# All engine orders, PSUM homes and the split of elementwise work drawn anew, in a two-block attention kernel on one core

## The diff under test

The same products and elementwise steps are computed. The list of every engine is put in another order, and the `*_PS` tables are drawn to fit. `h_norm(0)` stands before the statistics of images 5, 6 and 7 in DVE's list, after them before. `val_copy` of images 0, 1, 2, 3, 4 and 6 moves from DVE to ACT, `x1T_low` of 0, 1, 3 and 4 from DVE to POOL; DVE takes on net one more each of `normal_probs`, `h_low`, `x1_plus_bias` and `m_copy`, two more of `v_copy`, and one less of `pT_copy`. The filler products (`turn_over`) after the first eleven go from 8 to 3. The diff, cut to the homes of four steps, the stores, some steps of POOL and ACT, and the first parts of the lists of DVE and PE:

```diff
-        GATHER_PS = [1, 3, 4, 7, 3]
-        U_PS = [6, 5, 4, 0, 5, 6, 1, 7]
-        S_PS = [2, 7, 2, 7, 3, 0, 3, 1]
-        VAL_PS = [1, 4, 5, 3, 1, 0, 5, 1]
...
+        GATHER_PS = [1, 2, 5, 2, 0]
+        U_PS = [4, 6, 1, 5, 7, 1, 7, 0]
+        S_PS = [7, 3, 2, 6, 4, 2, 0, 5]
+        VAL_PS = [4, 2, 2, 6, 0, 7, 4, 7]
...
             sp.wait_ge(y_ready, 1)
             store(0)
             sp.wait_ge(y_ready, 2)
+            store(2)
+            sp.wait_ge(y_ready, 3)
             store(4)
-            sp.wait_ge(y_ready, 3)
-            store(2)
             sp.wait_ge(y_ready, 4)
+            store(3)
+            sp.wait_ge(y_ready, 5)
             store(7)
-            sp.wait_ge(y_ready, 5)
-            store(1)
             sp.wait_ge(y_ready, 6)
             store(6)
             sp.wait_ge(y_ready, 7)
             store(5)
             sp.wait_ge(y_ready, 8)
-            store(3)
+            store(1)
...
+            def x1T_low(b):
+                pool.tensor_tensor(x1T_lo[:, b, :], x1T[:, b, :], x1T_hi[:, b, :].bitcast(F32),
+                                   ALU.subtract).then_inc(x1T_lo_ready, 1)
...
             set_rstd(3)
-            pool.wait_ge(s_inv_ready, 1)
-            normal_probs(0)
-            pool.wait_ge(h_hi_ready, 2)
-            h_low(5)
-            h_low(3)
-            pool.wait_ge(h_hi_ready, 3)
-            h_low(4)
+            pool.wait_ge(s_inv_ready, 2)
...
-            normal_probs(1)
-            pool.wait_ge(x1T_ready, 1)
-            x1_plus_bias(0)
-            pool.wait_ge(s_inv_ready, 3)
-            normal_probs(4)
+            pool.wait_ge(h_hi_ready, 4)
+            h_low(5)
             pool.wait_ge(h_hi_ready, 5)
             h_low(7)
+            pool.wait_ge(x1T_hi_ready_act, 1)
+            x1T_low(0)
+            pool.wait_ge(h_hi_ready, 6)
...
                 act.activation(hT_hi[:, b, :], hT[:, b, :], ACT.Copy).then_inc(h_hi_ready, 1)
 
             def val_copy(b):
-                act.activation(vals[:, b, :, :], pairs(VAL_PS[b]), ACT.Copy).then_inc(val_ready_act, 1)
+                act.activation(vals[:, b, :, :], pairs(VAL_PS[b]), ACT.Copy).then_inc(val_ready, 1)
...
+            act.wait_ge(h_ready, 3)
+            h_high(2)
             act.wait_ge(h_ready, 4)
             h_high(3)
-            h_high(5)
-            act.wait_ge(h_ready, 5)
-            h_high(4)
-            act.wait_ge(h_ready, 6)
-            h_high(2)
-            act.wait_ge(val_done, 3)
-            val_copy(5)
+            act.wait_ge(val_done, 1)
+            val_copy(0)
             act.wait_ge(smax_ready, 2)
             s_exp(1)
             act.wait_ge(u_done, 3)
             u_high(2)
+            act.wait_ge(val_done, 3)
+            val_copy(1)
+            val_copy(3)
             act.wait_ge(u_done, 4)
-            u_high(5)
+            u_high(3)
+            act.wait_ge(pT_done, 1)
+            pT_copy(0)
+            act.wait_ge(h_ready, 5)
+            h_high(4)
+            act.wait_ge(h_ready, 6)
+            h_high(5)
+            act.wait_ge(val_done, 5)
+            val_copy(4)
+            val_copy(2)
+            act.wait_ge(h_ready, 7)
+            h_high(7)
...
+            def s_max(b):
+                dve.tensor_reduce(neg_smax[:, b, :], full(S_PS[b]), AX_X, ALU.max, negate=True).then_inc(smax_ready, 1)
+
+            def h_low(b):
+                dve.tensor_tensor(hT_lo[:, b, :], hT[:, b, :], hT_hi[:, b, :].bitcast(F32),
+                                  ALU.subtract).then_inc(h_lo_ready_dve, 1)
+
...
+            def normal_probs(b):
+                dve.tensor_tensor(probs[:, b, :, :], probs[:, b, :, :], s_inv[:, b, :].unsqueeze(2).to_broadcast([P, J, L]),
+                                  ALU.mult).then_inc(pn_ready_dve, 1)
...
-            def val_copy(b):
-                dve.tensor_copy(vals[:, b, :, :], pairs(VAL_PS[b])).then_inc(val_ready_dve, 1)
...
-            def x1T_low(b):
-                dve.tensor_tensor(x1T_lo[:, b, :], x1T[:, b, :], x1T_hi[:, b, :].bitcast(F32),
-                                  ALU.subtract).then_inc(x1T_lo_ready_dve, 1)
...
-                                  ALU.mult).then_inc(pn_ready_dve, 1)
 
             def y_sum(b):
                 dve.scalar_tensor_tensor(out=y_all[:, b, :], in0=wide(Y_PS[b]), scalar=sig[:, :], in1=y_all[:, b, :],
@@ -734,306 +738,307 @@
             spread_stats(0)
             dve.wait_ge(x_in[1], 16)
             channel_stats(1)
+            dve.wait_ge(stats_ready, 2)
+            spread_stats(1)
+            dve.wait_ge(sig_plus, 1)
+            sigmoid()
+            dve.wait_ge(gather_done, 1)
+            group_stats(0)
             dve.wait_ge(x_in[2], 16)
             channel_stats(2)
-            dve.wait_ge(stats_ready, 2)
-            spread_stats(1)
-            dve.wait_ge(gather_done, 1)
-            group_stats(0)
+            dve.wait_ge(mv_ready, 1)
+            add_eps(0)
+            dve.wait_ge(gather_done, 2)
+            group_stats(1)
             dve.wait_ge(x_in[3], 16)
             channel_stats(3)
-            dve.wait_ge(mv_ready, 1)
-            add_eps(0)
-            dve.wait_ge(stats_ready, 4)
-            spread_stats(2)
+            dve.wait_ge(mv_ready, 2)
+            add_eps(1)
             dve.wait_ge(x_in[4], 16)
             channel_stats(4)
+            dve.wait_ge(rstd_ready, 1)
+            set_scales(0)
+            dve.wait_ge(a_bias_done, 1)
+            a_bias_copy()
+            dve.wait_ge(scales_ready, 1)
+            h_norm(0)
+            dve.wait_ge(rstd_ready, 2)
+            set_scales(1)
+            spread_stats(2)
+            dve.wait_ge(scales_ready, 2)
+            h_norm(1)
+            dve.wait_ge(x_in[6], 16)
+            channel_stats(6)
             dve.wait_ge(x_in[5], 16)
             channel_stats(5)
-            dve.wait_ge(rstd_ready, 1)
-            set_scales(0)
             dve.wait_ge(x_in[7], 16)
             channel_stats(7)
-            dve.wait_ge(scales_ready, 1)
-            h_norm(0)
-            dve.wait_ge(a_bias_done, 1)
-            a_bias_copy()
-            dve.wait_ge(gather_done, 2)
-            group_stats(1)
-            sigmoid()
+            dve.wait_ge(stats_ready, 7)
             spread_stats(3)
-            dve.wait_ge(mv_ready, 2)
-            add_eps(1)
             dve.wait_ge(gather_done, 3)
             group_stats(2)
-            dve.wait_ge(x_in[6], 16)
-            channel_stats(6)
+            dve.wait_ge(stats_ready, 8)
+            spread_stats(4)
             dve.wait_ge(mv_ready, 3)
             add_eps(2)
-            dve.wait_ge(stats_ready, 8)
-            spread_stats(4)
+            dve.wait_ge(s_done, 1)
+            s_max(0)
+            dve.wait_ge(rstd_ready, 3)
+            set_scales(2)
+            dve.wait_ge(gather_done, 5)
+            group_stats(3)
+            dve.wait_ge(scales_ready, 3)
+            h_norm(2)
+            h_norm(3)
+            dve.wait_ge(s_done, 2)
+            s_max(1)
+            dve.wait_ge(h_hi_ready, 1)
+            h_low(2)
+            dve.wait_ge(h_hi_ready, 2)
+            h_low(3)
+            dve.wait_ge(v_bias_done, 1)
+            v_bias_sum()
+            s_recip(0)
+            add_eps(3)
+            dve.wait_ge(s_inv_ready, 1)
+            normal_probs(0)
+            dve.wait_ge(probs_ready, 2)
+            s_recip(1)
+            group_stats(4)
+            dve.wait_ge(rstd_ready, 4)
+            set_scales(3)
             dve.wait_ge(y_bias_done, 1)
             y_bias_scaled()
-            group_stats(3)
-            dve.wait_ge(val_done, 1)
-            val_copy(0)
-            dve.wait_ge(rstd_ready, 2)
-            set_scales(1)
-            dve.wait_ge(mv_ready, 4)
-            add_eps(3)
-            dve.wait_ge(scales_ready, 2)
-            h_norm(1)
-            add_beta()
-            dve.wait_ge(s_done, 1)
-            s_max(0)
-            dve.wait_ge(rstd_ready, 4)
-            set_scales(3)
-            set_scales(2)
-            dve.wait_ge(scales_ready, 3)
+            dve.wait_ge(scales_ready, 4)
+            h_norm(4)
+            add_eps(4)
             h_norm(5)
-            dve.wait_ge(scales_ready, 4)
-            h_norm(3)
-            dve.wait_ge(val_done, 2)
-            val_copy(1)
-            h_norm(4)
-            group_stats(4)
-            dve.wait_ge(probs_ready, 1)
-            s_recip(0)
-            dve.wait_ge(v_bias_done, 1)
-            v_bias_sum()
-            h_norm(2)
-            dve.wait_ge(mv_ready, 5)
-            add_eps(4)
-            dve.wait_ge(s_done, 2)
-            s_max(1)
-            dve.wait_ge(h_hi_ready, 4)
-            h_low(2)
-            dve.wait_ge(val_done, 5)
-            val_copy(2)
-            val_copy(4)
-            dve.wait_ge(pT_done, 1)
-            pT_copy(0)
-            dve.wait_ge(val_done, 6)
-            val_copy(3)
-            dve.wait_ge(probs_ready, 2)
-            s_recip(1)
-            dve.wait_ge(u_hi_ready, 1)
```

(431 more changed lines are left out.)

700 lines of the change are left out of this document (232 added, 468 removed).

## The computation

```python
# block 0
h = group_norm(x, 32 groups) * gn_scale + gn_bias
q, k, v = h @ wq + bq, h @ wk + bk, h @ wv + bv
attn = softmax(q @ k.T * 128 ** -0.5)            # 256 x 256 for each image
x1 = (attn @ v) @ wo + bo + x
# block 1: linear attention, 8 heads of 16
q, k, v = split(x1 @ w_qkv + b_qkv)
q = softmax(q, over the 16 channels of a head)
k = softmax(k, over the 256 tokens)
y = x1 + ((q @ (k.T @ v)) @ w_out + b_out) * sigmoid(gamma) + beta
```

## The kernel as it stood

| | before |
|---|---|
| device time, median of 3 (lowest to highest) | 61.57 us (61.06 to 61.93) |
| profiled execution: its own time / span | 62.16 us / 60.3 us |
| granted TensorE clock, share of full speed | 1.00 |
| PE busy (matmul) | 54.2 us, 90% |
| DVE busy | 53.4 us, 89% |
| ACT busy | 36.9 us, 61% |
| POOL busy | 34.6 us, 57% |
| chain that ended last | PE 44%, DVE 38%, DMA 7% |

### Its profile

The page is one execution under the profiler, slowest core; times in us unless marked ns, Lnnn a source line. Parts: engine busy times, 40 slices in busy tenths (PEclk is TensorE's granted clock), DMA queues, the critical chain, the costliest instruction groups (busy, mean ns, idle before and its releaser), DMA issues.

```text
span 60.3 us, 1137 instructions
## 1 busy us (share of the span) xinstructions
PE 54.2 (90%) x365; PEld 49.4 (82%) x365; DVE 53.4 (89%) x172; ACT 36.9 (61%) x119; POOL 34.6 (57%) x59
## 2 busy tenths in 40 slices
PE   4999959799899999998799999999999999999800
PEld 4969939599599999885799999997988989999500
DVE  3367769999999999999999999999999999999920
ACT  1713006069577099998453799996729999954100
POOL 4885308724999400999070967499589209870000
PEclk9999999999999999999999999999999999999999
DMA  0689710000000000000000000000202000000383
GB/s 0 190 259 290 238 70 0 0 0 0 5 0 11 0 0 0 0 5 0 0 0 0 0 0 11 0 0 0 87 0 87 0 0 0 0 0 16 127 268 126
DMA packets 2742, 2.70 MB, mean 45 GB/s; under 512 B 304, under 2 KB 2608, under 8 KB 2736
## 3 DMA queue, kind: packets, MB, share of 16 engines
q1 hardware_dynamic: 2592, 2.49, 12.8%
q10 hardware_dynamic: 144, 0.14, 0.7%
HBM read 1.58 MB, written 1.05 MB: 44 GB/s over the span
## 4 chain that ended last, share of the span: by engine, by line
PE 44%; DVE 38%; DMA 7%; SPq 5%; issue 1%
PE bank L1100 7%; DMA xT_all<-in_x 7%; PE bank L1121 6%; PE bank L1045 5%; DVE neg_smax L648 5%; SPq L169 5%; PE bank L1105 5%; DVE hT L628 4%; PE bank L1046 4%; PE bank L1047 4%; PE bank L1094 4%; PE bank L1129 4%; DVE vals L642 3%; PE bank L1116 3%; DVE y_all L724 3%; PE bank L1126 3%
## 5 line engine op out<-in xcount | busy, mean ns | idle before, releaser
L256 POOL TENSOR_TENSOR probs<-probs,s_inv 128x512 f32<-128x512 f32 x7 | 7.8, 1115 | 4.9 <-DVE s_inv L651 4.9
L394 ACT ACTIVATE probs<-bank,neg_smax 128x256 f32<-128x256 f32 x16 | 7.4, 473 | 3.4 <-DVE neg_smax L648 3.3
L1100 PE MATMUL bank<-probsT,vals 128*128 128x256 f32 x32 | 8.2, 384 | 0.0
L271 POOL TENSOR_TENSOR q<-q,q_max 128x256 f32<-128x256 f32 x7 | 4.3, 623 | 5.6 <-DVE q_max L692 5.5
L1045 PE MATMUL bank<-x1T_hi,w_hi 128*128 128x256 f32 x16 | 5.8, 362 | 0.6 <-DVE x1T_lo L676 0.6
L1100 PEld LDWEIGHTS bank<-probsT,vals 128*128 128x128 f32 x32 | 5.6, 189 | 0.6
L602 DVE BATCH_NORM_STATS2 stats<-xT_all 128x6 f32<-128x256 f32 x8 | 3.2, 406 | 2.8 <-DMA xT_all<-in_x 2.8
L267 POOL TENSOR_TENSOR q<-q,q_inv 128x256 f32<-128x256 f32 x8 | 4.9, 621 | 1.1 <-DVE q_inv L702 1.0
L648 DVE TENSOR_REDUCE neg_smax<-bank 128x2 f32<-128x512 f32 x8 | 5.4, 680 | 0.0
L250 POOL TENSOR_TENSOR rstd<-mv,neg_half 128x2 f32<-128x2 f32 (+1 forms) x5 | 3.4, 676 | 3.4 <-DVE mv L620 3.4
L264 POOL TENSOR_TENSOR y_all<-x1T,y_bias 128x256 f32<-128x256 f32 x6 | 3.8, 631 | 2.4 <-DVE x1T L669 2.3
(11 more groups left out here) (118 smaller groups left out, 179.3 us busy)
## 6 DMA issues: line engine op xcount, KB each, us to landing
xT_all<-in_x SPq DMA_DIRECT2D x8, 128.0 KB, 3.2
out_y<-y_all SPq DMA_DIRECT2D x8, 128.0 KB, 1.8
one_s<-in_w_one SPq DMA_DIRECT2D x1, 256.0 KB, 4.0
qk_s<-in_w_qk ACTq DMA_DIRECT2D x1, 134.0 KB, 2.8
vo_s<-in_w_vo SPq DMA_DIRECT2D x1, 128.0 KB, 3.9
```

Of the source, the lines that this page charges most:

```text
L256: pool.tensor_tensor(probs[:, b, :, :], probs[:, b, :, :], s_inv[:, b, :].unsqueeze(2).to_broadcast([P, J, L]), ALU.mult).then_inc(pn_read ...
L394: e = act.activation(probs[:, b, j, :], full(S_PS[b])[:, j, :], ACT.Exp, bias=neg_smax[:, b, j:j + 1], accum_out=s_sum[:, b, j:j + 1])
L1100: m = pe.matmul(wide(ATT_PS[b]), vals[:, b, k, :], probsT[:, b, k, :], start=(k == 0), stop=(k == J - 1))
```

## Expected

The prediction took DVE to bound the kernel from about 8 to 29 us, then PE. Start 1.3 us plus idle 0.8 us, less new waits 0.7 us, gave 1.4 us gained: 60.2 us, range 58.8 to 61.6.

## Measured

The kernel now needs 3.6% less time.

The changed kernel takes 59.28 us (median of 4 runs, 59.20 to 59.49) where the kernel before takes 61.61 us (61.06 to 61.93): a ratio of 0.9637, 95% interval 0.9562 to 0.9711. The profiled execution took 59.27 us with a span of 57.5 us at full granted clock. The profiled execution of before, at 62.16 us, was 0.55 us above its own median, so the two spans differ by 2.8 us where the times differ by 2.33 us.

The account below looks back on a forecast made before the run.

Parts of the forecast that it names:

- That DVE and then PE bound the kernel, and that the place to win is before 29 us: Waits lie on DVE from about 8 to 29 us, then on PE, which has no gap to give back.
- That the first score product comes 1.3 us earlier, near 7.6 us: PE's start: h_norm(0) needs only images 0 to 4, so the product moves from 8.88 us to near 7.6.
- That part of the start is lost again: After PE's earlier start, it has few steps it may do until later images are normalised; no separate size given.
- That DVE gets 2.7 us lighter: DVE's list: 5.4 us of copies and low parts leave, 1043 ns and about 1.7 us come, mostly before 29 us.
- The first split product: On PE at 16.66 us, behind a low part of h on DVE; claimed about 2.5 us earlier.
- That the moves give back 0.8 us of PE's idle time and new waits take 0.7 us: PE regains perhaps 0.8 us of idle; new waits for DVE's probabilities and ACT's copies cost 0.7 us.
- The sum: Whole kernel: 1.3 us from the start plus 0.8 us of idle, less 0.7 us of new waits: 1.4 us gained.
- The way to the other side: Mid-kernel, reordered image chains through DVE, ACT and POOL leave PE two uncounted waits of a microsecond each: 62.2 us.

## Looking back

### Why the prediction came out inside its range and where it missed

The gain of 2.33 us has two causes of about the same size, and experiments show both. One is the moves off DVE. With the six value copies on ACT and the four low parts of x1 on POOL, and all old orders kept, the kernel took 60.27 us against 61.41 us, and with the low parts moved alone 60.59 us against 61.48 us. The other is the earlier start of PE, 7.02 us for the first product with a normalised image (the first score product) instead of 8.88. With the first two normalisations put back behind the last statistics, and the clock held by more filler products, the changed kernel took 60.73 us instead of 59.28 us, for a start at 9.12 us; for the 1.86 us of the change this makes about 1.3 us, an estimate in proportion. The start pays only with the moves, as far as was tried: with four low parts back on DVE and the early start kept, the kernel took 61.46 us, no better than before the change.

The parts are not additive. Undone one by one in the new orders, low parts, value copies and start cost 2.2, 1.0 and 1.45 us, twice the whole gain. A reading of this, not shown, is that the new lists are drawn tightly around the lighter DVE, and a step put back into them delays others; another place in the list for the four low parts might cost less, which was not tried. What the new orders and PSUM homes bring by themselves was not measured alone. The gain in old orders (1.1 to 1.3 us) and the start (about 1.3 us) leave nothing over for them in sum, but they do shift idle time: between 40 and 50 us PE idled 0.90 us before the change, 1.06 us with the moves alone and 0.03 us with the whole change, and between 35 and 40 us 0.08, 0.07 and 0.73 us.

The idle times here and below are counted from PE's timeline, from the first score product to the end of the last product, with each product at its pace (0.11 to 0.216 us).

- **That DVE and then PE bound the kernel, and that the place to win is before 29 us: held for the larger part.** By 30 us PE had done 2.50 us more of products than before the change, and its last products end 2.44 us earlier. That PE has no gap to give back from 29 us on did not hold: it gave back 0.87 us between 40 and 50 us, and lost 0.65 us between 35 and 40 us. There it waited for a value copy from ACT at 35.13 us, at the end of a stretch from 27.16 us on in which the chain of waits was on DVE and then on ACT.
- **That the first score product comes 1.3 us earlier, near 7.6 us: right in mechanism, too small.** It came at 7.02 us, 1.86 us earlier. The normalisation of image 0 no longer stands behind the statistics of images 5 and 7 (the statistics of image 6 came after it before the change too). The new list also takes the group statistics of image 0 before the statistics of image 2 (4.94 us instead of 5.60), which the forecast left out, and the normalisation starts at 6.55 us.
- **That part of the start is lost again: held.** PE's lead falls from 1.71 us at 15 us to 1.18 us at 20 us, with a wait of 0.78 us for a normalised image until 15.74 us.
- **That DVE gets 2.7 us lighter: held**, 2.5 us by busy time. The first split product, forecast 2.5 us earlier, came 4.2 us earlier (12.44 us instead of 16.66).
- **That the moves give back 0.8 us of PE's idle time and new waits take 0.7 us: the step that failed.** It put the net at 0.1 us. PE's idle time fell by 1.02 us, from 4.47 to 3.45. The time given back was sized too small: 1.20 us came back between 25 and 30 us and 0.87 us between 40 and 50 us. The new waits were too small as well: 0.72 us were lost between 15 and 20 us and 0.65 us between 35 and 40 us. The low part that PE waited for at 29.00 us was priced at the mean of its group, 738 ns; it took 1.25 us there, and with the low parts alone on POOL the idle time between 25 and 30 us fell from 1.20 to 0.32 us.
- **The sum:** forecast 1.4 us, measured 2.33 us. In the two profiled runs it is 1.86 us of start, less 0.44 us of products that now come after the first score product and came before it earlier, plus 1.02 us of idle time: 2.44 us at the last product. Behind it another 0.36 us are gained, which makes the 2.8 us between the spans; the profiled run of before was 0.55 us above its median. The time of 59.28 us lies inside the range of 58.8 to 61.6, in its lower part. That it is no further off is partly luck: idle time given back and new waits were both sized too small, and the two errors take from each other.
- **The way to the other side, two new waits of a microsecond each beyond those counted (62.2 us), did not come about:** the two new waits are 0.78 and 0.46 us.

### What to carry to other kernels

A step on the busiest engine is priced by what it holds up, not by its mean: the low part that took 1.25 us on DVE, beside a step of POOL, and held PE up was worth moving although POOL takes 735 ns for it. When work on a critical engine is put off until a late transfer has landed, look for steps that need only the earlier transfers and put them into that wait. When a step is put back to measure its worth, check the granted clock first: with a gap on PE of 2.45 us instead of 1.06 us it averaged 0.54 and 0.61 of full speed for 4 us here, and hid what was to be measured.

### What was not expected

A tiny step can take a microsecond on DVE. In the changed kernel the scales of two images (128x2) stand behind POOL's normalisation of probabilities; these are DVE's and POOL's timelines at 14 us (start us, us, instruction):

```profile
14.25 0.99 DVE L638 TENSOR_TENSOR gn_a<-rstd,qk_s 128x2 f32<-128x2 f32 x1 [0.23 <-POOL rstd L250]
```

```profile
14.18 1.03 POOL L256 TENSOR_TENSOR probs<-probs,s_inv 128x512 f32<-128x512 f32 x1
```

The step of DVE starts 0.07 us after POOL's and ends 0.03 us after it; in the kernel before the same group took 136 to 159 ns. PE's wait of 0.78 us until 15.74 us hangs on it: the normalised image that PE waits for comes behind it in DVE's list. It is the same pattern as the low part of x1 in the kernel before, which ran for 1.25 us from 27.69 us, took 407 ns at its quickest, and ended 0.28 us after a normalisation of probabilities on POOL. The Trainium skill, page "SBUF — State Buffer", section "SBUF: two separate sides", has a rule for this: a DVE step with two SBUF inputs and a GpSimd step that reads SBUF exclude each other for a whole instruction. Both traces agree: both held steps have two inputs in SBUF, and each ended within 0.3 us after POOL's step.

The granted clock fell after a gap of PE at the start. With a gap of 1.06 us before the first score product it stayed at full (the changed kernel). With the first two normalisations put back the gap was 2.45 us; in the profiled run the clock then averaged 0.61 and 0.54 of full speed from 8 to 12 us, so mostly its lower level of 1.2 GHz. Over the four runs of that kernel the times spread from 60.88 us, at a mean clock of 0.995, to 63.51 us, at 0.945, so the clock did not fall alike in all of them. With 22 fillers in that gap the times spread from 60.38 to 60.85 us.
